# Waits carried by the operation behind them, in an attention and feed-forward kernel on eight cores

## What was changed

Where a wait stands directly in front of an operation, the wait instruction is removed and the operation carries the condition (`_wait_ge`). This is done on TensorE, VectorE, ScalarE and GpSimd, for one wait per operation. Where several waits stand in a row, the earlier ones stay; so do many waits in front of a group of operations. SyncE's waits stay. On TensorE the slot wait of a score half, the ring wait of a chunk and the bank wait of a feed-forward unit go onto the first matmul of their group. The diff, cut to its main places (the others have the same form):

```diff
@@ ScalarE
             def exponential(again, n):
...
-                act.wait_ge(scored, again * HALVES + n + 1)
                 act.activation(ring[:, n % RING, :], score_ps[n % SCORE_SLOTS], ACT.Exp,
-                               bias=0.0 if again else shift[:, g:g + 1], scale=SCALE).then_inc(exped, 1)
+                               bias=0.0 if again else shift[:, g:g + 1], scale=SCALE)._wait_ge(scored, again * HALVES + n + 1).then_inc(exped, 1)
@@ VectorE, normalising a group
                 for k in range(EH):
...
-                    dve.wait_ge(rden_ready, EH * n + k + 1)
                     dve.tensor_tensor(attn[:, k, :].rearrange("p (s m d) -> p s m d", m=2, d=HD),
...
-                                      .to_broadcast([P, blocks // 2, 2, HD]), ALU.mult).then_inc(attn_ready, 1)
+                                      .to_broadcast([P, blocks // 2, 2, HD]), ALU.mult)._wait_ge(rden_ready, EH * n + k + 1).then_inc(attn_ready, 1)
@@ GpSimd
-                    pool.wait_ge(y_ready, n + 1)
-                    pool.tensor_scalar(y_hi[:, f, :], y[f % 2], 1.0, 0.0, ALU.mult, ALU.add).then_inc(y_hi_ready, 1)
+                    pool.tensor_scalar(y_hi[:, f, :], y[f % 2], 1.0, 0.0, ALU.mult, ALU.add)._wait_ge(y_ready, n + 1).then_inc(y_hi_ready, 1)
@@ TensorE, fc1 and fc2 units
-                    side_is_free()
                     for i, (w, lo) in enumerate(zip(w1, parts)):
                         mm = pe.matmul(place, w[:, k * F + f * P:k * F + (f + 1) * P], (hT_hi, hT_lo)[lo][:, k, :],
                                        start=(i == 0), stop=(i == len(parts) - 1))
+                        if i == 0 and done > 1:
+                            mm._wait_ge(side_free, done - 1)
@@ TensorE, scores
-            def score(target, t, h, shifted):
+            def score(target, t, h, shifted, exped_before=0):
                 g, c = divmod(t, CH)
                 for b in range(COPIES):
                     half = slice(b * K_ROWS, (b + 1) * K_ROWS)
                     mm = pe.matmul(target[:, b * QT:(b + 1) * QT], keys[half, g, c, :],
                                    queries[half, g, 4 * h:4 * h + 4, :].rearrange("p c n -> p (c n)"),
                                    start=True, stop=not shifted)
+                    if exped_before and b == 0:
+                        mm._wait_ge(exped, exped_before)
...
-                if n >= SCORE_SLOTS:
-                    pe.wait_ge(exped, again * HALVES + n - SCORE_SLOTS + 1)
-                score(score_ps[n % SCORE_SLOTS], t, h, again).then_inc(scored, 1)
+                exped_before = again * HALVES + n - SCORE_SLOTS + 1 if n >= SCORE_SLOTS else 0
+                score(score_ps[n % SCORE_SLOTS], t, h, again, exped_before).then_inc(scored, 1)
@@ TensorE, weighing a chunk
-                pe.wait_ge(exped, again * HALVES + 2 * t + 2)
                 for q in range(QS):
                     mm = pe.matmul(acc_ps[g % 2][q * VW:(q + 1) * VW, :], values[:, g, c, :],
...
+                    if q == 0:
+                        mm._wait_ge(exped, again * HALVES + 2 * t + 2)
```

More of the change, by code:

```diff
@@ L457, in _ @@
             pool.memset(minus_ones, -1.0).then_inc(minus_ones_ready, 1)
[L458 removed]
             pool.affine_select(out=ident[:, :], in_=ident[:, :], compare_op=ALU.not_equal, fill=1.0,
[L460 removed]
+                               base=0, pattern=[[-1, P]], channel_multiplier=1)._wait_ge(ident_ready, 1).then_inc(ident_ready, 1)
             pool.memset(minus_scale[:, :], 0.0).then_inc(minus_scale_ready, 1)
[L462 removed]
             pool.affine_select(out=minus_scale[:, :], in_=minus_scale[:, :], compare_op=ALU.not_equal, fill=-SCALE,
[L464 removed]
+                               base=0, pattern=[[-1, P]], channel_multiplier=1)._wait_ge(minus_scale_ready, 1).then_inc(minus_scale_ready, 1)
             pool.memset(values[:, :, :, HD:VW], 1.0).then_inc(value_ones_ready, 1)
[L466 to L467 removed]
+            pool.tensor_scalar(ones_r[:, :], ones[0:2, :], 1.0, 0.0, ALU.mult, ALU.add)._wait_ge(ones_ready, 1).then_inc(ones_r_ready, 1)
             def square(g):
[L471 removed]
                 pool.tensor_tensor(q_sq[:, g, :].rearrange("p (c d) -> p c d", d=HD), values[:, g, :, 0:HD],
[L473 removed]
+                                   values[:, g, :, 0:HD], ALU.mult)._wait_ge(values_ready, g + 1).then_inc(q_sq_ready, 1)
             def round_weights(n):
[L477 removed]
                 pool.tensor_scalar((w1_hi, w2_hi)[n][:, :], (w1_int, w2_int)[n][:, :], -128.0, 1.0,
[L479 removed]
+                                   ALU.add, ALU.mult)._wait_ge(w_loaded[n], 16).then_inc(w_hi_ready, 1)
             pool.wait_ge(q0_hi_ready, 1)
@@ L492, in _ @@
             for g in range(1, GROUPS):
-                pool.wait_ge(q_rows_ready, g)
                 pool.tensor_copy(values[:, g, :, 0:HD].rearrange("p (c h) d -> p h c d", h=EH),
-                                 q_rows[:, g, :].rearrange("p (h d c) -> p h c d", h=EH, d=HD)).then_inc(values_ready, 1)
+                                 q_rows[:, g, :].rearrange("p (h d c) -> p h c d", h=EH, d=HD))._wait_ge(q_rows_ready, g).then_inc(values_ready, 1)
                 square(g)
             for h in range(EH):
[L498 to L501, removed]
+                pool.tensor_scalar(hT_hi[:, h, :], hT[:, h, :], 1.0, 0.0, ALU.mult, ALU.add)._wait_ge(side_free, side_count(0, ("turn_h", h))).then_inc(hT_hi_ready, 1)
+                pool.tensor_tensor(hT_lo[:, h, :], hT[:, h, :], hT_hi[:, h, :].bitcast(F32), ALU.subtract)._wait_ge(hT_hi_ready, h + 1)\
                     .then_inc(hT_lo_ready, 1)
@@ L522, in finish @@
                         .then_inc(gated, 1)
-                    pool.wait_ge(gated, again * IN_LOOP + g + 1)
-                    pool.tensor_tensor(res[:, g, :, :], res[:, g, :, :], xT[:, g, :, :], ALU.add)\
+                    pool.tensor_tensor(res[:, g, :, :], res[:, g, :, :], xT[:, g, :, :], ALU.add)._wait_ge(gated, again * IN_LOOP + g + 1)\
                         .then_inc(res_ready, 1)
@@ L542, in _ @@
             act.dma_start(bq_sb[:, :], bq_row).then_inc(bq_loaded, 16)
-            act.wait_ge(ones_ready, 1)
-            act.activation(warm_exp[:, :], ones[:, 0:1], ACT.Exp)
-            act.wait_ge(bq_in_psum, 1)
+            act.activation(warm_exp[:, :], ones[:, 0:1], ACT.Exp)._wait_ge(ones_ready, 1)
             act.activation(bq_by_place.rearrange("p (c h d) -> p c h d", h=EH, d=HD),
[L547 to L553, removed]
+                           bq_ps.rearrange("p (h d c) -> p c h d", h=EH, d=HD), ACT.Copy)._wait_ge(bq_in_psum, 1).then_inc(bq_saved, 1)
+            act.activation(x0_T[:, :, :], x0_ps.rearrange("p (h n) -> p h n", h=EH), ACT.Copy)._wait_ge(x0_turned, 1).then_inc(x0_T_ready, 1)
+            act.activation(spread_keys(0, FIRST_KEYS), row_part(0, FIRST_KEYS), ACT.Copy)._wait_ge(q0_hi_ready, 1).then_inc(key_hi_spread[0], 1)
+            act.activation(q_sq[:, 0, :].rearrange("p (c d) -> p c d", d=HD), values[:, 0, :, 0:HD], ACT.Square)._wait_ge(values_ready, 1)\
                 .then_inc(q_sq_ready, 1)
@@ L558, in _ @@
                                .to_broadcast([P, CH // 2, 2, HD]), ACT.Copy).then_inc(query_lo_spread, 1)
-            act.wait_ge(query_bank_turned, 1)
-            act.activation(queries[:, 0, 0:4, :].rearrange("p c n -> p (c n)"), query_bank[0], ACT.Copy).then_inc(queries0_ready[0], 1)
+            act.activation(queries[:, 0, 0:4, :].rearrange("p c n -> p (c n)"), query_bank[0], ACT.Copy)._wait_ge(query_bank_turned, 1).then_inc(queries0_ready[0], 1)
             act.wait_ge(keys0_ready, 1)
-            act.wait_ge(w_sum_in_psum, 1)
-            act.activation(minus_w_sum, w_sum_ps, ACT.Copy).then_inc(w_sum_saved, 1)
+            act.activation(minus_w_sum, w_sum_ps, ACT.Copy)._wait_ge(w_sum_in_psum, 1).then_inc(w_sum_saved, 1)
             def tanh(again, f):
@@ L583, in tanh_u @@
             def tanh_u(again, h):
-                act.wait_ge(side_free, side_count(again, ("fc2", h, FC - 1)))
-                act.activation(gate_tanh[:, h, :], u_half[:, h, :], ACT.Tanh).then_inc(gate_tanh_ready, 1)
+                act.activation(gate_tanh[:, h, :], u_half[:, h, :], ACT.Tanh)._wait_ge(side_free, side_count(again, ("fc2", h, FC - 1))).then_inc(gate_tanh_ready, 1)
             def exponential(again, n):
@@ L623, in inverse_deviation @@
                 part = slice(first, last)
-                dve.wait_ge(step, count)
                 dve.tensor_scalar(ln_rstd[:, part].bitcast(I32), ln_half[:, part].bitcast(I32), 1, None,
-                                  ALU.logical_shift_right).then_inc(step, 1)
+                                  ALU.logical_shift_right)._wait_ge(step, count).then_inc(step, 1)
                 yield
-                dve.wait_ge(step, count + 1)
                 dve.tensor_scalar(ln_rstd[:, part].bitcast(I32), ln_rstd[:, part].bitcast(I32), -1.0,
-                                  RSQRT_GUESS, ALU.mult, ALU.add).then_inc(step, 1)
```

(93 more changed lines are left out.)

18 lines of the change are left out of this document (5 added, 13 removed).

## The program it belongs to

```python
xn = layernorm(x)                                  # x: 2 x 2048 x 256, float32
q  = xn @ wq.T + bq                                # queries, keys and values are all q
qh = q.reshape(16, b, s, 16)
a  = softmax(qh @ qh^T / 16)
s  = (a @ qh).reshape(b, s, 256) @ wu.T + bu
h  = layernorm(xn) * gamma + beta
y  = silu(h @ dequant(fc1_q) + fc1_bias)           # 256 -> 1024
z  = y @ dequant(fc2_q) + fc2_bias                 # 1024 -> 256
x  = x + s * silu(xn + 0.5 * z)
```

## The kernel as it stood

| what | us |
|---|---|
| median of 3 runs | 168.26 |
| the profiled execution's own time | 167.88 |
| its span on the slowest core (cores: 164.2 to 166.3) | 166.3 |
| TensorE matmul busy | 156.0 (94%) |
| ScalarE busy | 141.8 (85%) |
| VectorE busy | 74.2 (45%) |
| GpSimd busy | 34.8 (21%) |
| TensorE / ScalarE busy in the stretch 0 to 15.2 | 12.83 / 4.70 |
| in 15.2 to 60 | 42.75 / 41.62 |
| in 60 to 110 | 49.76 / 49.41 |
| in 110 to 157 | 46.16 / 45.47 |
| in 157 to 166.3 | 4.53 / 0.63 |

### One profiled run, no edit

How to read it: one execution, slowest core, us unless ns; L and a number is a source line. 1 busy time by engine, 2 the same in 40 slices (tenths; PEclk the granted TensorE clock), 3 DMA queues, 4 the chain that set the end, 5 groups by cost and what they waited for, 6 DMA issues and landing times.

```text
span 166.3 us, 3197 instructions; the slowest of 8 cores (164.2 to 166.3 us)
## 1 busy us (share of the span) xinstructions
PE 156.0 (94%) x969; PEld 63.1 (38%) x969; DVE 74.2 (45%) x165; ACT 141.8 (85%) x150; POOL 34.8 (21%) x48
## 2 busy tenths in 40 slices
PE   6898899999999999999999999999999999999880
PEld 6476443243334232433233244333233333233170
DVE  0555868645343845153544842131314343313291
ACT  3135969999999999999999999999999989999610
POOL 6023404457000404041534040013000000000240
PEclk9999999999999999999999999999999999999996
DMA  7519910599999999910000000000000000000022
GB/s 90 185 43 198 366 44 0 90 109 122 121 109 109 126 116 113 119 15 4 0 0 0 6 0 0 0 4 0 0 0 4 2 0 0 4 0 0 2 67 69
DMA packets 9461, 9.30 MB, mean 56 GB/s; under 512 B 1121, under 2 KB 8674, under 8 KB 9186
## 3 DMA queue, kind: packets, MB, share of 16 engines
q1 hardware_dynamic: 9440, 9.07, 38.8%
q10 hardware_dynamic: 2, 0.00, 0.0%
HBM read 3.83 MB, written 0.52 MB: 26 GB/s over the span
## 4 chain that ended last, share of the span: by engine, by line
PE 87%; issue 4%; DVE 3%; ACT 3%; DVEq 0%; POOL 0%; ACTq 0%; POOLq 0%
PE accs L1227 36%; PE scores L1187 25%; PE accs L1169 6%; PE accs L1179 6%; PE accs L1076 2%; PE scores L1052 2%; ACT ring L593 2%; PE accs L1156 1%; PE accs L1063 1%; PE accs L1245 1%; PE scores L1076 1%; PE scores L1094 1%; DVE q_rows L656 1%; PE scores L1082 1%; PE accs L1046 1%
## 5 line engine op out<-in xcount | busy, mean ns | idle before, releaser
L593 ACT ACTIVATE ring<-scores,shift 128x1024 f32<-128x1024 f32 x128 | 132.3, 1124 | 5.4 <-PE scores L1187 4.7
L1227 PE MATMUL accs<-ring,values 128*32 128x512 f32 x512 | 66.2, 602 | 1.4 <-DVE q_rows L656 0.7
L1187 PE MATMUL scores<-queries,keys 64*128 64x512 f32 x256 | 49.3, 452 | 0.8 <-DVE keys L747 0.3
L1187 PEld LDWEIGHTS scores<-queries,keys 64*128 64x128 f32 x256 | 21.7, 184 | 45.4 <-issue 44.6
L834 DVE SCALAR_TENSOR_TENSOR u_half<-accs,s_eighth,u_half 128x512 f32<-128x512 f32 x14 | 10.5, 751 | 28.6 <-PE accs L1179 28.6
L1227 PEld LDWEIGHTS accs<-ring,values 128*32 128x32 f32 x512 | 11.3, 108 | 25.0 <-issue 24.8
L510 POOL TENSOR_SCALAR y_hi<-y_sb 128x512 fp32r<-128x512 f32 x8 | 5.0, 621 | 56.6 <-DVE y_sb L823 56.6
L814 DVE SCALAR_TENSOR_TENSOR y_pre<-accs,cols,y_pre 128x512 f32<-128x512 f32 x8 | 6.0, 752 | 12.6 <-PE accs L1169 12.6
L810 DVE TENSOR_SCALAR y_pre<-accs,cols 128x512 f32<-128x512 f32 x8 | 6.5, 808 | 9.1 <-PE accs L1169 9.1
L512 POOL TENSOR_TENSOR y_lo<-y_sb,y_hi 128x512 fp32r<-128x512 f32 x8 | 10.3, 1286 | 1.2
L521 POOL TENSOR_TENSOR xn<-hT,hn 128x256 f32<-128x256 f32 x2 | 1.5, 728 | 43.1 <-DVE hn L840 43.1
(11 more groups left out here) (119 smaller groups left out, 116.2 us busy)
## 6 DMA issues: line engine op xcount, KB each, us to landing
w_int<-fc_q SPq DMA_DIRECT2D x2, 1024.0 KB, 9.0
keys<-q_hi SPq DMA_DIRECT2D x12, 128.0 KB, 8.1
keys<-q_lo SPq DMA_DIRECT2D x12, 128.0 KB, 8.5
queries<-q_hi SPq DMA_DIRECT2D x12, 64.0 KB, 8.0
queries<-q_lo SPq DMA_DIRECT2D x12, 64.0 KB, 8.6
out_cols<-xn SPq DMA_DIRECT2D x4, 128.0 KB, 2.6
xT<-x_cols SPq DMA_DIRECT2D x1, 384.0 KB, 6.5
x_in<-x_rows SPq DMA_DIRECT2D x1, 384.0 KB, 7.0
```

The costliest lines, as they stand in the source:

```text
L593: act.activation(ring[:, n % RING, :], score_ps[n % SCORE_SLOTS], ACT.Exp, bias=0.0 if again else shift[:, g:g + 1], scale=SCALE).then_inc ...
L1187: mm = pe.matmul(target[:, b * QT:(b + 1) * QT], keys[half, g, c, :], queries[half, g, 4 * h:4 * h + 4, :].rearrange("p c n -> p (c n)"), ...
L1227: mm = pe.matmul(acc_ps[g % 2][q * VW:(q + 1) * VW, :], values[:, g, c, :], ring[:, (2 * t + q // 2) % RING, q % 2 * QT:(q % 2 + 1) * QT], ...
```

## Timing with the edit

Change in run time: -1.5%.

The kernel after took 165.53 us (median of 4 runs, 165.12 to 166.12) against 168.09 us before (4 runs): ratio 0.9854, 95% interval 0.9817 to 0.9892. That is 2.56 us less, by the interval 1.8 to 3.1 us. The profiled execution after took 165.12 us, with spans of 161.9 to 163.6 us on the cores.

What follows compares the result with a forecast made beforehand. The prediction took ScalarE and TensorE as both full in the body, with chains of short operations in opening and tail. Body 0.4 us at most plus opening and tail 0.6 us: about 1.0 us off 168.26, so 167.2 us, between 165.3 and 168.7.

Steps and rivals of the forecast that it cites:

- a met wait costs nothing where TensorE's queue has run ahead: TensorE in the body: a wait already met when reached costs next to nothing, read from sixteen value matmuls in 1.92 us.
- the body keeps its pace: Body: nearly all waits are already met, so removing them gains nothing beyond ScalarE's late waits, 0.4 us at most.
- ScalarE's 13 late waits: Body: the only waits counted there, at an estimated 0.03 us each, 0.4 us at most.
- Seven exponentials in 7.57 us: ScalarE in the body: a step of about 1.08 us where one takes 1.12, so lone waits open no gap.
- ScalarE's term: Body: 13 late waits on ScalarE at an estimated 0.03 us, 0.4 us at most.
- The estimate of 0.03 to 0.04 us for a late wait: Saving per late wait: 0.03 us on ScalarE in the body, about 0.04 us per step in opening and tail.
- TensorE's 49.76 busy us of 50: Body, 60 to 110 us: TensorE busy 49.76 of 50 us, taken as a sign that it is full.
- 0.6 us for opening and tail: Chains of short operations: some 8 steps in the opening and 8 in the tail, about 0.04 us saved at each.
- its half: Tail: some 8 steps at about 0.04 us each, counted within the 0.6 us for opening and tail.
- the rival that the wait on a weight load would keep it from running ahead: TensorE: about 64 second halves of score pairs each expose some 0.1 us, half hidden by ScalarE; 171.5 us; slower: 0.12.

## Afterwards

### Why the prediction was right in direction and too small

**The main cause.** TensorE's sequencer spends about 0.105 us on each lone wait, met or not, and where it has not run ahead of the matmuls, that time stands between two groups. With TensorE's waits alone carried, the body, which is the stretch between first and last exponential, fell from 140.54 to 139.50 us, the largest part of the 1.67 us that the whole change takes out of it; with the lone wait for exponentials doubled in the kernel before, it rose to 142.20 us. From the last exponential to the value matmuls behind it are 0.04 us without a lone wait, 0.14 us with one and 0.24 us with two.

**The hardware's part in it.** Lone waits in a row follow each other on TensorE after 0.105 us at the least, though each is recorded with 0.051 us. The Trainium skill, "Perfetto Trace Analysis", "Per-engine timelines", says that a sequencer-only instruction holds the sequencer until its semaphores are met and that its recorded window leaves out what lies around its execution, while an engine's instruction is pushed into a wait queue and the sequencer decodes on. The trace agrees: 0.051 us recorded against the 0.105 us of spacing, and 0.10 us less from the last exponential to the value matmuls once their wait is carried.

**Right: a met wait costs nothing where TensorE's queue has run ahead.** The prediction read this from sixteen value matmuls that took 1.92 us across a wait. After, those are 1.92 us again, and 174 of 211 steps from one group of TensorE's matmuls to the next keep their length within 0.01 us (some of these may be set by ScalarE instead, which the count does not tell apart).

**Wrong: the step from there to "the body keeps its pace", with only ScalarE's 13 late waits counted, 0.4 us at most.** The rows that it was read from held a late start themselves. Seven exponentials in 7.57 us, a step of 1.08 us where one takes 1.12, were taken as gapless; but a record runs about 0.12 us into the next, and exponentials that follow at once are 0.996 us apart. Two of the six steps were 1.189 and 1.263 us, and the change shortened the first of these to 1.060 us. In the whole body, on core 4, 24 of the 117 steps with no other ScalarE operation between the two exponentials were longer than 1.03 us.

ScalarE's term came out near its size, as the body lost 0.44 us with ScalarE's waits alone carried, but by luck: nine intervals were shorter by 0.03 to 0.07 us and two were longer, where 13 times 0.03 us had been reckoned. What was left out are TensorE's own late waits (1.04 us alone) and those of VectorE and GpSimd (0.22 us alone). The estimate of 0.03 to 0.04 us for a late wait was low on every engine: about 0.06 us at a late exponential, 0.07 us on VectorE (0.14 us for two waits of the first norm) and 0.10 us on TensorE. The place that gained most, where five lone waits stood between the first scores and the values, fell from 0.85 to 0.66 us, but by estimate 0.165 us of that is a pause of the sequencer between two met waits, whose cause is open. The other intervals that became shorter with TensorE's waits alone carried lost 0.11 us at most. TensorE's 49.76 busy us of 50 hid its part of this, as matmuls overlap and their ends are modelled.

**Partly right: 0.6 us for opening and tail, 0.04 us at each of some 16 steps.** The tail gave 0.23 us of its half (6.98 to 6.75 us on all cores): 0.06 us with TensorE's waits alone carried, 0.15 us with those of VectorE and GpSimd. In the opening 0.13 us is firm, between the first key transpose and the first exponential, all of it ScalarE's; the mean gain of 0.34 us there lies within what transfers move from core to core. The profiled execution before was itself a late one: its first exponentials stand 14.33 us into the span, as a mean of the cores, against 14.06 to 14.14 us with TensorE's waits alone carried, with VectorE's and GpSimd's alone and with the wait doubled, though none of these shortened that last part of the opening. VectorE's norm chain was 0.14 us shorter for nothing, since TensorE's transposes behind it did not end earlier.

**Not borne out: the rival that the wait on a weight load would keep it from running ahead, with 171.5 us.** The condition does sit on the load, but the second group's load still starts 0.45 us into a run of 1.92 us. The Trainium skill, "TensorE: Matmul & The Clock Gate", "Step-by-step: what each phase is for", says that TensorE's queue pulls weight loads ahead of matmuls in flight. The trace agrees, with that same 0.45 us, for a load that carries a wait already met.

**The sum.** Forecast were 167.2 us and about 1.0 us less; measured 165.53 us and 2.56 us less, inside the stated 165.3 to 168.7 us but near its edge. The term that was far too small is the body's, 0.4 us against 1.67 us. Body, tail and the firm part of the opening make 1.67 + 0.23 + 0.13 = 2.0 us, inside the interval of 1.8 to 3.1 us; whether the other half microsecond belongs to the change or to the arrival of transfers is open. The three parts alone, by their ratios, make 0.7 + 0.5 + 0.15 = 1.35%, the whole 1.46%.

### What to carry to other kernels

Look for the wait on TensorE that comes late and count it with the lone waits behind it, up to the operation; there each costs about 0.1 us, so let the operation carry the late one, and on ScalarE likewise for about 0.06 us. Met waits deep inside a well-fed queue can stay. To see which is which, compare the steps from start to start at several places: an engine shown as busy all the time, with no idle time between two records, can still lose time there.

### What was not expected of the hardware

Lone waits are dearest on TensorE: recorded with 0.051 us and never closer than 0.105 us, against 0.017 us and 0.055 us on ScalarE and 0.021 us and 0.050 us on VectorE. A wait given to a matmul is carried by its weight load, and once met it does not stop that load from running ahead of the matmuls before it, 0.45 us into a run of 1.92 us. And the instant of a late wait matters more than the number of waits: 482 instructions went, but only 15 intervals between exponentials changed by 0.02 us or more.
